# The loop's turn begins one step apart on two engines: ScalarE's with the copy of the third normalised rows, VectorE's with the sum of the exponents

## The chip, the cores and the metric

The kernel runs on one core of one Trainium2 chip. The metric is the device time of one execution in microseconds, as the median of several runs. Beside it stands a trace of one profiled execution, with the start and the length of the instructions of every engine. TensorE is called PE there (its weight loads PEld), VectorE DVE, ScalarE ACT, GpSimd POOL; a q behind a name (ACTq) marks work of that engine's sequencer.

## What is computed

A small vision tower over 128 images of 3 x 64 x 64. Each image becomes 16 patches and one class token, 17 rows of 192 numbers.

```
tokens  = patches @ W + b, with the class token in front
layer 0 = attention with 12 heads of 64, a top-k mask over the keys and softmax,
          then a feed-forward of 512 with quantised inputs and ternary weights
layer 1 = gated linear attention with 12 heads of 16 (elu features, causal sums),
          then a feed-forward of 128 and a norm with gamma and beta
out     = float32 rows, (128, 17, 192)
```

## The kernel before

**Groups and steps.** The 128 images are cut into 19 groups of 7 images, 119 rows each (the last has 2 images). A group passes through some 100 small steps on four engines. At any time seven groups are under way, each at another depth. Every engine has its own program, and the programs meet only through semaphores: a step waits until a count is reached (`wait_ge`), works, and counts up another (`then_inc`). So the order of the steps on each engine is written out by hand, in three lists: `fill`, `steady` and `drain`.

**The loop.** `program` (L379) issues them. The lists `fill` and `drain` are unrolled, with group numbers as constants. `steady` is one round of the pipeline; its numbers say how many groups the step is behind the newest. Two rounds, one for each parity of the buffers, make the body of a real loop, which each engine runs five times (rounds 8 to 17):

```
with eng.Fori(0, (end - first) // 2) as pair:
    for half in range(2):
        for behind, step in steady:
            step(2 * pair + (first + half - behind), (half + behind) % 2)
```

At the end of the body the engine's sequencer adds one to a register and branches back; five passes have one entry, four branches back and one fall out of the loop. In the body a wait compares with a register, so the body also holds register operations (several fused into one are FUSED_REGOPS in the trace). The line of the loop itself is L385. Between two branches back lies a second round without any branch.

**What stands at the seam on ScalarE.** The last step of the round is `a_norm3_T` (a copy by L1302: TensorE's transposed rows of the third norm go from bank_ffn into norm3T). The first is `a_q_1` (L1346, a copy of queries from bank_embed into qkT), then `a_exp` (L1353, the exponentials expd), `a_tanh_par` (L1443), `a_big_in` (L1379, needs quant_in of VectorE), `a_hid1`, `a_int_in` (L1384), `a_q_0` and `a_v0` (L1336, v from bank_att, which frees that bank for TensorE's next transposes, `t_probs2`, L1554 with wide as input).

**What stands at the seam on VectorE.** The last step is `v_shifted` (L892), the first `v_amax_in` (L964, one number a row), then `v_exp_sum` (L898, the sum over expd, which waits for ScalarE's `a_exp`), `v_unit_in` (L969, L970) and `v_quant_in` (L974, L976). TensorE's seam lies between `t_v1` and `t_params`, GpSimd's between `p_feat_k` and `p_wave`; SyncE has a loop of its own for the loads of the images.

Of the kernel before, what the change touches and what calls it, by code (L numbers as in the profile page):

```python
# [110 lines left out]
def build(nc, a, table, out):  # L111
    ctx = ExitStack()
    with ctx:
# [202 lines left out]
        E0, E1 = bank["embed"]  # L316
        A0, A1 = bank["att"]
# [28 lines left out]
        S = {n: sem("s_" + n) for n in step_names}  # L346
# [141 lines left out]
        def _(pool):  # L488
# [147 lines left out]
            def p_rstd4(g, p):  # L636
# [8 lines left out]
                (1, p_rstd2), (4, p_rstd0), (2, p_rstd1), (3, p_h0), (1, p_feat_k), (0, p_h3_beta), (0, p_rstd3), (1, p_wave),  # L645
                (1, p_terms), (1, p_series), (1, p_overlap), (2, p_scaled), (2, p_rms), (1, p_centred_sq), (1, p_den_sq), (1, p_rstd_h),
                (2, p_rstd2), (0, p_rstd4), (5, p_rstd0), (3, p_rstd1), (1, p_rstd3), (2, p_feat_k), (2, p_wave), (2, p_terms),
                (2, p_series), (2, p_overlap), (3, p_scaled), (3, p_rms), (4, p_h0), (2, p_den_sq), (1, p_h3_beta), (2, p_centred_sq),
                (2, p_rstd_h), (3, p_rstd2), (6, p_rstd0), (2, p_rstd3), (4, p_rstd1), (5, p_h0), (1, p_rstd4), (3, p_wave), (3, p_feat_k),
                (3, p_terms), (3, p_series), (3, p_overlap), (4, p_scaled), (6, p_h0), (4, p_rms), (2, p_rstd4), (3, p_den_sq),  # L650
                (2, p_h3_beta), (2, once(wait_late)), (3, p_centred_sq), (3, p_rstd_h), (4, p_rstd2), (7, p_rstd0), (3, p_rstd3),
                (5, p_rstd1), (4, p_feat_k),
# [23 lines left out]
        def _(dve):  # L676
# [454 lines left out]
            def v_result(g, p):  # L1131
# [50 lines left out]
                (0, v_centred), (0, v_den), (0, v_sq_sum), (2, v_h1), (1, v_h2), (1, v_stats2), (1, v_moments2), (3, v_pack1),  # L1182
                (3, v_pack0), (2, v_stats1), (0, v_att1), (1, v_norms2), (4, v_h0), (2, v_moments1), (3, v_top0), (4, v_stats0),
                (4, v_moments0), (3, v_fill0), (3, v_drop0), (3, v_pack3), (4, v_norm0), (3, v_pack2), (2, v_u_in), (0, v_h3), (3, v_top1),
                (1, v_feat_q), (1, v_feat_k), (2, v_umax_in), (3, v_score_sum), (0, v_stats3), (3, v_fill1), (2, v_amax_in),
                (0, v_moments3), (3, v_drop1), (1, v_hidT), (3, v_mix), (0, v_norm3), (3, v_least), (3, v_shifted), (3, v_exp_sum),
                (3, v_exp_inv), (2, v_unit_in), (3, v_probs), (2, v_quant_in), (3, v_wide0), (0, v_out4), (1, v_causal1), (1, v_causal0),
                (2, v_gated), (3, v_wide1), (1, v_causal2), (1, v_v1), (2, v_product), (2, v_umax_out), (2, v_row_gain), (2, v_amax_out),
                (2, v_unit_out), (1, v_num_sum), (2, v_quant_out), (1, v_centred), (0, v_stats4), (3, v_h1), (1, v_den), (1, v_sq_sum),
                (3, v_stats1), (0, v_moments4), (0, v_scaled4), (2, v_h2), (2, v_stats2), (3, v_moments1), (2, v_moments2), (4, v_pack1),  # L1190
                (4, v_pack0), (1, v_att1), (4, v_top0), (2, v_norms2), (5, v_h0), (4, v_fill0), (5, v_stats0), (5, v_moments0),
                (4, v_drop0), (1, v_h3), (4, v_pack3), (4, v_pack2), (5, v_norm0), (4, v_score_sum), (4, v_top1), (3, v_u_in),
                (1, v_stats3), (3, v_umax_in), (4, v_fill1), (1, v_moments3), (4, v_drop1), (0, v_result), (4, v_mix), (1, v_norm3),
                (4, v_least), (4, v_shifted), (2, v_feat_k), (2, v_feat_q), (3, v_amax_in), (2, v_hidT), (4, v_exp_sum), (4, v_exp_inv),
# [356 lines left out]
        def _(pe):  # L1551
# [556 lines left out]
```

How the kernel before makes its waits and increments, by code:

```python
        def late_setup(eng):  # L358
            eng.wait_ge(ready, READY)
            eng.wait_ge(ld_late, 16 * 6)
# [2 lines left out]
        def after(eng, semaphore, count):  # L364
            if not isinstance(count, int) or count > 0:
                eng.wait_ge(semaphore, count)
# [5 lines left out]
            def then(g, instruction):  # L373
                count[0] = count[0] % links + 1
                instruction.then_inc(semaphore, 1)
                eng.wait_ge(semaphore, g * links + count[0])
# [39 lines left out]
        @block.sync  # L416
# [50 lines left out]
            load(ld_att, w_o0[:, :, :], a["L0_attn_w_out"].rearrange("(k p) n -> p k n", p=128))  # L467
            load(ld_att, g_in[:, :], a["L0_ffn_g_in"].partition_broadcast(ROWS))
            load(ld_att, g_out[:, :], a["L0_ffn_g_out"].partition_broadcast(ROWS))
            load(ld_late, w_g1[:, :, :], a["L1_attn_Wb1"].rearrange("(k p) n -> p k n", k=2))
            load(ld_late, gamma[:, :], a["L1_ffn_gamma"].partition_broadcast(ROWS))
            load(ld_late, beta[:, :], a["L1_ffn_beta"].partition_broadcast(ROWS))
            load(ld_late, w1[HALF:HALF + 1, 0, :], row(a["L1_ffn_b1"]))
            for g in range(2, 4):
                load_strips(g, g % 2)
            sp.wait_ge(setup_row, 1)
            load(ld_late, w_qkv1[HALF:HALF + 1, 0, :], b_qkv1[:, :])
            sp.wait_ge(setup_row, 2)
            load(ld_late, w_p1[HALF:HALF + 1, 0, :], b_p1[:, :])
# [48 lines left out]
            def p_h0(g, p):  # L529
                pool.wait_ge(S["norm0"], g + 1)
                if isinstance(g, int) and g == 0:
```

## Time and profile before

| | us |
|---|---|
| median of 3 runs | 590.83 (590.08 to 591.07) |
| span of the profiled execution, first to last instruction | 585.6 |
| TensorE matmul busy in it | 570.0 (97%) |
| VectorE, ScalarE, GpSimd busy | 437.6, 314.5, 304.9 |
| granted TensorE clock, mean | 0.996 |

The profile has the span alone for its own execution; the median of the timed runs lies 5.2 us above it, which is what stands before the first and behind the last instruction. Busy shares say which engine has the most work. They don't say what a late step costs; for that the starts of single instructions in a round have to be compared.

### The profile page before, as it was taken

How to read it: one execution, taken by the hardware profiler on the slowest of the kernel's cores; microseconds unless marked ns; L12 is line 12 of the kernel's file. 1: busy time of each engine (PE TensorE's matmuls, PEld its weight loads, DVE VectorE, ACT ScalarE, POOL GpSimd, SP SyncE). 2: the span in 40 equal slices, each digit the busy share in tenths (PEclk: the TensorE clock that was granted, in tenths of full speed). 3: DMA queues.
4: the chain of work that ended last, by engine and by line, in shares of the span. 5: the costliest groups of instructions: out<-in, count | busy, mean ns of one | idle time of the engine just before them, and what ended most of it. 6: DMA issues, size and time to landing. Idle time of an engine off the chain costs nothing.

```text
span 585.6 us, 15935 instructions
## 1 busy us (share of the span) xinstructions
PE 570.0 (97%) x5261; PEld 453.7 (77%) x5261; DVE 437.6 (75%) x2101; ACT 314.5 (54%) x849; POOL 304.9 (52%) x788
## 2 busy tenths in 40 slices
PE   8999999999999999999999999999999999999996
PEld 5677778887878888889888888888888887766552
DVE  0597586869685979778786979797887878796543
ACT  2253747465655565574738384755657382644420
POOL 2001145455565565565556575756555554855744
PEclk9999999999999999999999999999999999999999
DMA  9730110000100000101000000000000000000000
GB/s 236 184 96 1 27 28 21 25 2 7 50 2 8 7 25 8 31 1 30 18 12 24 6 24 6 24 6 30 0 13 0 6 1 2 8 2 2 7 7 14
DMA packets 11061, 14.69 MB, mean 25 GB/s; under 512 B 2159, under 2 KB 8656, under 8 KB 11016
## 3 DMA queue, kind: packets, MB, share of 16 engines
q1 hardware_dynamic: 8712, 12.44, 8.0%
q10 hardware_dynamic: 2304, 1.67, 1.0%
q8 instruction: 25, 0.41, 0.3%
q14 instruction: 20, 0.16, 0.1%
HBM read 12.44 MB, written 1.67 MB: 24 GB/s over the span
## 4 chain that ended last, share of the span: by engine, by line
PE 86%; DVE 7%; issue 2%; ACT 2%; POOL 2%; POOLq 0%; DVEq 0%; ACTq 0%
PE bank_embed L1729 8%; PE bank_att L1832 6%; PE bank_lin L1910 6%; PE bank_embed L1673 5%; PE bank_embed L1738 5%; PE bank_lin L1934 5%; PE bank_att L1554 5%; PE bank_att L1821 4%; PE bank_att L1688 4%; PE bank_lin L1554 4%; PE bank_att L1559 3%; PE bank_att L1784 3%; PE bank_embed L1554 3%; PE bank_ffn L1554 3%; PE bank_lin L1973 2%; PE bank_lin L1948 2%
## 5 line engine op out<-in xcount | busy, mean ns | idle before, releaser
L522 POOL TENSOR_TENSOR rstd<-spread,minus_half 119x1 f32<-119x1 f32 (+1 forms) x95 | 56.3, 593 | 7.5
L1729 PEld LDWEIGHTS bank_embed<-norm0T,w_qkv 128*128 128x128 f32 x456 | 55.4, 193 | 3.9 <-ACT qkT L1346 1.0
L1729 PE MATMUL bank_embed<-norm0T,w_qkv 128*128 128x119 f32 (+1 forms) x456 | 58.1, 278 | 0.0
L521 POOL TENSOR_TENSOR spread<-moments,gain_eps 119x1 f32<-119x1 f32 x57 | 11.1, 195 | 87.2 <-DVE moments L801 87.2
L522 POOL TENSOR_TENSOR rstd_h<-spread_h,minus_half 119x12 f32<-119x12 f32 x19 | 43.6, 2294 | 1.5
L565 POOL TENSOR_TENSOR feat_k<-feat_qk,consts 128x238 f32<-128x238 f32 (+1 forms) x38 | 23.6, 641 | 38.5 <-DVE feat_qk L1052 38.5
L1832 PE MATMUL bank_att<-w_o,att0T 128*119 128x192 f32 (+1 forms) x228 | 41.6, 329 | 0.2 <-ACT att0T L1374 0.2
L1673 PE MATMUL bank_embed<-w_tok,patchT 128*119 128x192 f32 (+1 forms) x228 | 41.7, 333 | 0.0
L551 POOL TENSOR_TENSOR scaled<-product,g_out 119x512 f32<-119x512 f32 x19 | 25.1, 1319 | 31.9 <-DVE product L990 31.9
L1346 ACT COPY qkT<-bank_embed 128x357 f32<-128x357 f32 (+1 forms) x76 | 33.0, 444 | 10.8 <-PE bank_embed L1738 10.1
L1302 ACT COPY att1T<-bank_lin 96x238 f32<-96x238 f32 (+1 forms) x19 | 6.6, 346 | 59.2 <-PE bank_lin L1554 59.2
L1673 PEld LDWEIGHTS bank_embed<-w_tok,patchT 128*119 128x119 f32 (+1 forms) x228 | 35.6, 179 | 3.0 <-ACT patchT L1320 0.9
L916 DVE TENSOR_TENSOR weightsT<-bank_lin,consts 119x476 f32<-119x476 f32 (+1 forms) x57 | 35.1, 626 | 3.8 <-PE bank_lin L1934 3.8
L1910 PEld LDWEIGHTS bank_lin<-norms2T,w_qkv 97*128 97x128 f32 (+1 forms) x304 | 36.0, 191 | 2.3 <-ACT norms2T L1302 2.2
L1328 ACT COPY norm0T<-bank_embed 128x238 f32<-128x238 f32 (+1 forms) x19 | 6.7, 350 | 57.9 <-PE bank_embed L1554 57.8
L1910 PE MATMUL bank_lin<-norms2T,w_qkv 97*128 97x119 f32 (+3 forms) x304 | 37.5, 277 | 0.0
L831 DVE TENSOR_REDUCE scores<-bank_att 119x51 f32<-119x357 f32 (+1 forms) x76 | 35.9, 507 | 1.9 <-PE bank_att L1784 1.8
L1832 PEld LDWEIGHTS bank_att<-w_o,att0T 128*119 128x119 f32 (+1 forms) x228 | 35.5, 179 | 1.3 <-ACT att0T L1374 0.6
L1361 ACT ACTIVATE wide<-probs,consts 119x68 f32<-119x68 f32 x133 | 35.2, 349 | 0.0
L1738 PE MATMUL bank_embed<-norm0T,w_qkv_rest 64*128 64x119 f32 (+1 forms) x456 | 35.0, 287 | 0.0
L871 DVE MATCH_REPLACE8 kept<-top,scores 119x20 f32<-119x20 f32 x228 | 34.4, 163 | 0.0
L1934 PE MATMUL bank_lin<-feat_qk,feat_k 32*119 32x119 f32 (+1 forms) x456 | 32.6, 274 | 1.4 <-issue 1.3
(255 smaller groups left out, 1567.7 us busy)
## 6 DMA issues: line engine op xcount, KB each, us to landing
strips<-x SPq DMA_DIRECT2D x18, 336.0 KB
out<-result ACTq DMA_DIRECT2D x18, 89.2 KB
w_qkv<-L_attn_w_qkv SPq DMA_DIRECT2D x2, 576.0 KB, 7.0
w_in_raw<-L_ffn_w_in SPq DMA_DIRECT2D x1, 768.0 KB, 11.6
w_tok_raw<-L_tok_W SPq DMA_DIRECT2D x1, 576.0 KB
w_qkv_rest<-L_attn_w_qkv SPq DMA_DIRECT2D x2, 288.0 KB, 8.6
w_o<-L_attn_w_out SPq DMA_DIRECT2D x1, 576.0 KB
w_qkv_raw<-L_attn_Wqkv SPq DMA_DIRECT2D x1, 432.0 KB
```

Source lines behind the costliest of these rows:

```text
L522: pool.tensor_tensor(rstd_out, spread, minus_half[0:ROWS, 0:spread.shape[1]], ALU.pow) \
L831: dve.tensor_reduce(scores[0:r, place:place + 3, TOKENS - 1::-1], parts(src, 3)[0:r, :, 0:r].rearrange("p h (b j) -> p h j b", j=TOKENS), ...
L871: last = dve.match_replace(kept[:, h, :], top[:, h, :], scores[:, h, :], BIG)
L916: dve.tensor_tensor(dst[0:r, :, 0:r], src[0:r, :, 0:r], mask[0:r, 0:r].unsqueeze(1).to_broadcast([r, 4, r]), ALU.mult).then_inc(ready_sem, 1)
L1361: last = act.activation(wide[:, 8:12, b], probs[:, 8:12, :], ACT.Copy, scale=block_mask[:, b * TOKENS:b * TOKENS + 1])
L1554: return pe.transpose(dst, src, identity)
L1673: last = pe.matmul(E0[0:r, 0:EMBED], patchT[:, k, 0:r], w_tok[:, k, :], start=k == 0, stop=k == CHUNKS - 1)
L1729: pe.matmul(parts((E0, E1)[s], 3)[:, j, 0:r], w_qkv0[:, tile * 128:(tile + 1) * 128], norm0T[:, s, 0:r], start=j == 0, stop=False, skip_gr ...
L1738: last = pe.matmul(parts((E0, E1)[s], 3)[:, j, 0:r], w_qkv0_rest[rows, n, j * 128:(j + 1) * 128], norm0T[rows, 1 - s, 0:r], start=False, s ...
L1832: last = pe.matmul(A1[0:r, 0:EMBED], att0T[:, t, 0:r], w_o0[:, t, :], start=t == 0, stop=t == QTILES - 1)
L1910: last = pe.matmul(parts(L1, 4)[:, j, 0:r], w_qkv1[0:rows, k, first:first + 128], norms2T[0:rows, 2 + k, 0:r], start=k == 0, stop=k == 1)
L1934: last = pe.matmul(lin[0:r, lin_column[slot]:lin_column[slot] + r], feat_k[32 * q:32 * q + 32, odd, t, 0:r], feat_qk[32 * q:32 * q + 32, t ...
```

## The change

In the list of ScalarE the step `a_norm3_T` moves from the end of the round to its beginning, one group further behind; the lists before and behind the loop lose and gain one copy of it. In the list of VectorE the step `v_amax_in` moves from the beginning of the round to its end, so that the round begins with `v_exp_sum`. Each engine still executes the same steps in the same order: unrolled, the lists of before and after are equal, for all four engines. What moves is the place in that order where the loop is entered, branches back and is left. The other lists are only wrapped anew.

ScalarE, the ends of the three lists (the rest of the diff is of the same kind):

```
...
-                (7, a_norm0T), (2, a_store), (4, a_exp_qk), (4, a_tanh_hid), (4, a_relu_qk), (3, a_norm3_T),
+                (7, a_norm0T), (2, a_store), (4, a_exp_qk), (4, a_tanh_hid), (4, a_relu_qk),
             ]
             steady = [
-                (1, a_q_1), (2, a_exp), (4, a_tanh_par), (3, a_big_in), (5, a_hid1), (3, a_int_in), (1, a_q_0), (1, a_v0), (3, a_in_T),
...
+                (5, a_norm3_T), (1, a_q_1), (2, a_exp), (4, a_tanh_par), (3, a_big_in), (5, a_hid1), (3, a_int_in), (1, a_q_0), (1, a_v0),
...
```

VectorE, the first line of `steady` and of `drain`:

```
-                (3, v_amax_in), (2, v_exp_sum), (3, v_unit_in), (3, v_quant_in), (2, v_exp_inv), (2, v_probs), (2, v_wide0),
...
+                (2, v_exp_sum), (3, v_unit_in), (3, v_quant_in), (2, v_exp_inv), (2, v_probs), (2, v_wide0), (4, v_causal0), (5, v_out4),
...
-                (15, v_amax_in), (15, v_unit_in), (15, v_quant_in), (16, v_exp_sum), (16, v_exp_inv), (16, v_probs), (13, v_out4),
...
+                (15, v_unit_in), (15, v_quant_in), (16, v_exp_sum), (16, v_exp_inv), (16, v_probs), (13, v_out4), (13, v_stats4),
...
```

The built order on ScalarE at the entry of the loop, before; UNCONDITIONAL_BRANCH is the entry, and the first ISA row behind it is the place to which the branch back returns (ISA rows are fused register operations, names in brackets the semaphores waited for):

```order
L1438 ACTIVATE tanh_hid<-bank_lin 128x119 [waits s_hidT]
L1430 ACTIVATE relu_qk<-bank_lin 128x476 [waits s_feat_k_all,s_feat_q,s_qk1]
L1302 COPY norm3T<-bank_ffn 96x238 [waits s_norm3_turned]
L385 UNCONDITIONAL_BRANCH
L385 ISA
L367 ISA [waits s_qk_done0]
L1346 COPY qkT<-bank_embed 128x357 [waits s_dots]
L1352 REGISTER_ALU
```

The same place after:

```order
L1437 ACTIVATE tanh_hid<-bank_lin 128x119 [waits s_hidT]
L1429 ACTIVATE relu_qk<-bank_lin 128x476 [waits s_feat_k_all,s_feat_q,s_qk1]
L385 UNCONDITIONAL_BRANCH
L385 ISA
L1301 COPY norm3T<-bank_ffn 96x238 [waits s_norm3_turned]
L1343 REGISTER_ALU
L367 ISA [waits s_qk_done0]
L1345 COPY qkT<-bank_embed 128x357 [waits s_dots]
```

The branch target now lies ahead of the copy into norm3T. Between that copy and the one into qkT stay a register operation and the fused one that waits for s_qk_done0. At the other end of the body the branch back (COMPARE_AND_BRANCH) follows the tanh of hid. Before:

```order
L1436 COPY v_raw<-bank_lin 119x192 [waits s_v1,s_hid]
L1438 ACTIVATE tanh_hid<-bank_lin 128x119 [waits s_hidT]
L1302 COPY norm3T<-bank_ffn 96x238 [waits s_norm3_turned]
L385 REGISTER_ALU
L385 COMPARE_AND_BRANCH
L1346 COPY qkT<-bank_embed 128x357 [waits s_dots,s_qk_done0]
```

After:

```order
L1435 COPY v_raw<-bank_lin 119x192 [waits s_v1,s_hid]
L1437 ACTIVATE tanh_hid<-bank_lin 128x119 [waits s_hidT]
L385 REGISTER_ALU
L385 COMPARE_AND_BRANCH
L1301 COPY norm3T<-bank_ffn 96x238 [waits s_norm3_turned]
L1345 COPY qkT<-bank_embed 128x357 [waits s_dots,s_qk_done0]
```

On VectorE at the entry of the loop, before:

```order
L892 TENSOR_TENSOR shifted<-mixed,least 119x204 [waits s_expd,run_v_mix]
L1041 SCALAR_TENSOR_TENSOR hidT<-tanh_hid,bank_lin 128x119 [waits s_tanh_hid]
L958 TENSOR_REDUCE umax_in<-u_in 119x1 [waits run_v_in]
L385 UNCONDITIONAL_BRANCH
L385 ISA
L963 ISA [waits s_rstd1]
L964 TENSOR_SCALAR amax_in<-umax_in,rstd 119x1 [waits run_v_in]
L897 REGISTER_ALU
L898 TENSOR_REDUCE exp_sum<-expd 119x12 [waits s_expd]
```

After:

```order
L891 TENSOR_TENSOR shifted<-mixed,least 119x204 [waits s_expd,run_v_mix]
L1040 SCALAR_TENSOR_TENSOR hidT<-tanh_hid,bank_lin 128x119 [waits s_tanh_hid]
L957 TENSOR_REDUCE umax_in<-u_in 119x1 [waits run_v_in]
L963 TENSOR_SCALAR amax_in<-umax_in,rstd 119x1 [waits run_v_in,s_rstd1]
L385 UNCONDITIONAL_BRANCH
L385 ISA
L897 TENSOR_REDUCE exp_sum<-expd 119x12 [waits s_expd]
L967 ISA
L968 RECIPROCAL ainv_in<-amax_in 119x1 [waits run_v_quant]
```

The amax_in step now stands ahead of the seam, and the first instruction of the body is the sum over expd. One register operation is added ahead of half_c, the second instruction of `v_quant_in`.

## Rows read from the trace of the kernel before

**Rows 1.** First line of the page.

```profile
span 585.6 us, 15935 instructions
```

**Rows 2.** Busy time by round, copy into norm3T to the next; length stands second.

```profile
226.36:253.21 26.85, 26.76 (x264) 22.91 (x263) 22.05 (x109) 16.20 (x45) 15.93 (x41) 1.00 0.06 18
253.21:280.35 27.14, 27.01 (x264) 22.91 (x263) 22.09 (x109) 16.31 (x45) 16.09 (x41) 1.00 0.06 16
280.35:307.19 26.84, 26.76 (x264) 22.90 (x263) 22.06 (x109) 16.21 (x45) 15.93 (x41) 1.00 0.05 16
307.19:334.26 27.07, 26.95 (x264) 22.91 (x263) 22.12 (x109) 16.31 (x44) 16.07 (x41) 1.00 0.05 16
...
361.11:388.19 27.08, 26.96 (x264) 22.91 (x263) 22.11 (x109) 16.31 (x44) 16.07 (x41) 1.00 0.06 16
...
415.04:442.12 27.08, 26.96 (x264) 22.90 (x263) 22.11 (x109) 16.31 (x45) 16.07 (x41) 1.00 0.02 7
442.12:468.96 26.84, 26.76 (x264) 22.91 (x263) 22.06 (x109) 16.20 (x44) 15.90 (x41) 1.00 0.01 3
```

**Rows 3.** ScalarE in time, no branch here: start, length, instruction, idle before.

```profile
226.36 0.35 ACT L1302 COPY norm3T<-bank_ffn 96x238 f32<-96x238 f32 x1 [2.60 <-PE bank_ffn L1554]
226.61 0.46 ACT L1346 COPY qkT<-bank_embed 128x357 f32<-128x357 f32 x1
...
229.19 0.49 ACT L1336 COPY v<-bank_att 119x384 f32<-119x384 f32 x1
```

**Rows 4.** ScalarE in time, round that begins with a branch back.

```profile
253.21 0.35 ACT L1302 COPY norm3T<-bank_ffn 96x238 f32<-96x238 f32 x1 [2.61 <-PE bank_ffn L1554]
253.75 0.46 ACT L1346 COPY qkT<-bank_embed 128x357 f32<-128x357 f32 x1 [0.19 <-issue]
254.10 0.38 ACT L1353 ACTIVATE expd<-shifted 119x204 f32<-119x204 f32 x1
...
255.23 0.46 ACT L1379 ACTIVATE big_in<-u_in,quant_in 119x192 f32<-119x192 f32 x1 [0.35 <-DVE quant_in L974]
...
256.33 0.49 ACT L1336 COPY v<-bank_att 119x384 f32<-119x384 f32 x1
```

**Rows 5.** TensorE weight loads of that round.

```profile
256.14 0.16 PEld L1554 LDWEIGHTS bank_ffn<-ident_b,int_in 119*96 119x96 bf16 x2 [0.19 <-ACT int_in L1384]
...
256.87 0.49 PEld L1554 LDWEIGHTS bank_att<-consts,wide 119*119 119x119 f32 x4 [0.35 <-ACT v L1336]
```

**Rows 6.** Sequencers on the loop line: count, length ns, start us.

```profile
L385 DVEq COMPARE_BRANCH  x1: 63/63/63, 252.8 to 252.8; - x1
...
L385 DVEq FUSED_REGOPS  x1: 63/63/63, 253.2 to 253.2; - x1
...
L385 ACTq COMPARE_BRANCH  x1: 59/59/59, 253.3 to 253.3; - x1
L385 ACTq FUSED_REGOPS  x1: 50/50/50, 253.6 to 253.6; - x1
```

**Rows 7.** ScalarE in time, at the entry of the loop.

```profile
199.35 0.35 ACT L1302 COPY norm3T<-bank_ffn 96x238 f32<-96x238 f32 x1 [1.74 <-PE bank_ffn L1554]
199.61 0.46 ACT L1346 COPY qkT<-bank_embed 128x357 f32<-128x357 f32 x1
```

**Rows 8.** VectorE in time, without branch (226) and with (253).

```profile
226.37 0.20 DVE L964 TENSOR_SCALAR amax_in<-umax_in,rstd 119x1 f32<-119x1 f32 x1
227.37 0.36 DVE L898 TENSOR_REDUCE exp_sum<-expd 119x12 f32<-119x204 f32 x1 [0.80 <-ACT expd L1353]
...
253.38 0.21 DVE L964 TENSOR_SCALAR amax_in<-umax_in,rstd 119x1 f32<-119x1 f32 x1
254.51 0.36 DVE L898 TENSOR_REDUCE exp_sum<-expd 119x12 f32<-119x204 f32 x1 [0.92 <-ACT expd L1353]
```

**Rows 9.** DMA: instruction packets during the loop; landing of the constants.

```profile
q8 instruction: 1, 0.02, 0.0%
...
consts<-constants SPq DMA_DIRECT2D x1, 321.0 KB, 3.5
```

More of the change, by code:

```diff
@@ L644, in _ @@
                 (1, p_scaled), (1, p_rms), (0, p_centred_sq), (0, p_den_sq), (1, once(lambda: pool.wait_ge(ld_att, 48))), (0, p_rstd_h),
[L645 to L652, printed above, removed]
+                (1, p_rstd2), (4, p_rstd0), (2, p_rstd1), (3, p_h0), (1, p_feat_k), (0, p_h3_beta), (0, p_rstd3), (1, p_wave), (1, p_terms),
+                (1, p_series), (1, p_overlap), (2, p_scaled), (2, p_rms), (1, p_centred_sq), (1, p_den_sq), (1, p_rstd_h), (2, p_rstd2),
+                (0, p_rstd4), (5, p_rstd0), (3, p_rstd1), (1, p_rstd3), (2, p_feat_k), (2, p_wave), (2, p_terms), (2, p_series),
+                (2, p_overlap), (3, p_scaled), (3, p_rms), (4, p_h0), (2, p_den_sq), (1, p_h3_beta), (2, p_centred_sq), (2, p_rstd_h),
+                (3, p_rstd2), (6, p_rstd0), (2, p_rstd3), (4, p_rstd1), (5, p_h0), (1, p_rstd4), (3, p_wave), (3, p_feat_k), (3, p_terms),
+                (3, p_series), (3, p_overlap), (4, p_scaled), (6, p_h0), (4, p_rms), (2, p_rstd4), (3, p_den_sq), (2, p_h3_beta),
+                (2, once(wait_late)), (3, p_centred_sq), (3, p_rstd_h), (4, p_rstd2), (7, p_rstd0), (3, p_rstd3), (5, p_rstd1),
+                (4, p_feat_k),
             ]
@@ L1185, in _ @@
[L1185 to L1192, printed above, removed]
@@ new lines, in _ @@
+                (18, v_wide1), (15, v_out4), (16, v_causal0), (15, v_stats4), (16, v_causal1), (18, v_wide0), (15, v_moments4),
+                (17, v_gated), (17, v_product), (16, v_v1), (16, v_causal2), (17, v_umax_out), (17, v_row_gain), (17, v_amax_out),
+                (17, v_unit_out), (17, v_quant_out), (16, v_num_sum), (16, v_den), (16, v_centred), (16, v_sq_sum), (18, v_h1),
+                (18, v_stats1), (15, v_scaled4), (17, v_h2), (18, v_moments1), (17, v_stats2), (17, v_moments2), (16, v_att1),
@@ new lines, in _ @@
+                (17, v_norms2), (15, v_result), (16, v_h3), (16, v_stats3), (16, v_moments3), (18, v_u_in), (18, v_umax_in),
+                (18, v_amax_in), (18, v_unit_in), (18, v_quant_in), (16, v_norm3), (17, v_feat_q), (17, v_feat_k), (17, v_hidT),
+                (16, v_out4), (18, v_gated), (17, v_causal0), (17, v_causal1), (18, v_product), (17, v_v1), (17, v_causal2), (16, v_stats4),
+                (18, v_umax_out), (18, v_row_gain), (16, v_moments4), (18, v_amax_out), (18, v_unit_out), (17, v_num_sum),
@@ new lines, in _ @@
+                (17, zero_products(A0, 3)), (17, t_qk1), (17, t_hid), (16, t_norm3), (16, zero_products(A0, 2)), (16, t_hid1),
+                (17, t_params), (18, t_int_in), (16, t_out4), (18, zero_products(A0, 2)), (18, t_gate), (17, t_lin_first), (18, t_up),
+                (17, zero_products(A0, 6)), (17, t_lin_rest), (17, zero_products(A0, 4)), (17, t_num), (17, zero_products(A0, 3)),
+                (17, t_num_turn), (18, zero_products(A0, 9)), (18, t_int_out), (18, zero_products(A0, 1)), (18, t_down),
@@ new lines, in _ @@
+                (17, zero_products(A0, 8)), (17, t_att1), (17, zero_products(A0, 2)), (17, t_proj1), (18, t_norms2),
+                (18, zero_products(A0, 1)), (18, t_qk1), (18, t_hid), (17, t_norm3), (18, zero_products(A0, 2)), (18, t_params),
+                (18, zero_products(A0, 1)), (18, t_lin_first), (17, t_hid1), (17, zero_products(A0, 1)), (17, t_out4),
+                (18, zero_products(A0, 5)), (18, t_lin_rest), (18, zero_products(A0, 6)), (18, t_num), (18, zero_products(A0, 1)),
@@ L2089, in _ @@
+                (18, t_num_turn), (18, zero_products(A0, 22)), (18, t_att1), (18, zero_products(A0, 1)), (18, t_proj1),
+                (18, zero_products(A0, 11)), (18, t_norm3), (18, zero_products(A0, 1)), (18, t_hid1), (18, zero_products(A0, 1)),
+                (18, t_out4),
             ]
```

176 lines of the change are left out of this document (82 added, 94 removed).

## Prediction

> **What bounds the kernel now.** The span of the profiled execution comes first: 585.6 us [rows 1], 5.2 us under the median of 590.83. Then busy time by stretch, with a cut at every copy into norm3T, once a round [rows 2]. The reader sees two things. TensorE is busy for all but 0.1 us of each round, so TensorE sets the pace and a stall of it is time lost. And the rounds have two lengths, in turn: 26.84 or 26.85 us, and 27.14, 27.07, 27.08, 27.08 us (of the nine rounds seven stand in the rows; the other two are 26.85). The long ones are the rounds in which the engines branch back to the head of the loop, four times in all.
>
> Next, in time, where the difference arises. In a round without a branch ScalarE copies into norm3T at 226.36, into qkT at 226.61 and copies v at 229.19, 2.83 us behind the first [rows 3]. In a round with one the copy into qkT comes at 253.75 instead of 0.25 us behind 253.21, that is 0.29 late, with a gap that the profile calls issue, since nothing is waited for; v comes at 256.33, 3.12 us behind, late by the same 0.29 [rows 4]. It doesn't shrink on the way, as a chain of waits carries it: the exponentials (expd) are next on ScalarE, VectorE's sum waits for them and starts 1.01 us behind norm3T without a branch (227.37 against 226.36) and 1.30 with one (254.51 against 253.21) [rows 8]; quant_in follows the sum, and ScalarE's big_in now waits 0.35 us for it [rows 4]. TensorE ends the chain: 0.19 us idle for int_in and 0.35 us for v, ahead of weight loads that show no such idle time in the other rounds [rows 5].
>
> What is behind the 0.29 us is in the rows of the sequencers. ScalarE's compare-and-branch starts at 253.3 and takes 0.06 us, yet the next record, the fused register operations at the head of the body, starts only at 253.6 [rows 6]: most of the cost is the time until the sequencer has instructions from the branch's target. The branch is reached as soon as the copy into norm3T has started. Nothing ScalarE could have done covers it, since the idle 2.61 us lie *ahead* of that copy, where it waits for TensorE's transposes [rows 4]. VectorE pays about the same, its branch at 252.8 and the next record at 253.2 [rows 6], but only amax_in is late by it: 0.17 us behind norm3T (253.38) where it is 0.01 without a branch (226.37), and then VectorE still idles 0.92 us for expd [rows 8]. So one engine's branch of four is on the path: ScalarE's.
>
> **The change part by part.** *ScalarE's seam goes ahead of the copy into norm3T.* The branch is then reached when tanh of hid has started, at the beginning of the idle 2.61 us, and those 0.5 us (253.21 to some 253.7 now) end some 2 us before the copy can start. Cost there: nothing, covered by the wait for TensorE's transposes; if that cover were under 0.5 us, what exceeds it would come back one for one. Behind the copy two register instructions remain ahead of qkT. Their price is bounded by the entry of the loop, where the move of the counter and both fused operations stand in just that place: 199.35 to 199.61, 0.26 us [rows 7], against 0.25 without any. So they cost 0 to 0.01 us. Above, the bound is what stands between the first fused record and qkT in the long round, 253.6 to 253.75, some 0.15 us, if none of it overlapped with the copy; I take the entry, which has the same instructions in the same place. Gain: 27.14 + 27.07 + 27.08 + 27.08 = 108.37 us become 4 x 26.845 = 107.38, that is 0.99 us less. The upper bound of the gain is this too, as nothing else in a long round is longer; the lower bound is 0.99 - 4 x 0.15 = 0.39 us.
>
> *VectorE's seam goes behind amax_in.* amax_in returns to its place, worth 0.16 us on an engine that then waits. The branch is reached when amax_in has started, 0.02 us behind norm3T; from the branch at 252.8 to the start of amax_in at 253.38 it took 0.6 us to get through branch, head of the body and two fused operations, so the sum could start at about 0.02 + 0.6 = 0.6 us behind norm3T. It waits for expd until 1.01. Cost: nothing, covered by 0.4 us of that wait; without cover each 0.1 us would be 0.4 us in total. Had the seam stayed where it was, the sum would have been ready as well, so this half of the change gains nothing in time either: 0. The register operation added ahead of half_c lies on VectorE behind quant_in, which is the one that ScalarE waits for; at most 0.06 us (a fused record on VectorE [rows 6]), and the order behind it has a later reader only. I take 0.
>
> *The rest.* GpSimd, TensorE and SyncE keep their seams, no DMA and no work is added or removed, and entry and exit of the loop were free before. The sum: -0.99 us, from 585.6 to 584.6 in span and from 590.83 to 589.84, say 589.8 us, 0.17% less. What a measurement of this kernel can tell from no change is about 0.2%, or 1.2 us, so the likeliest result is a true gain just under what can be told.
>
> **A rule and a row.** The exposed part of a branch back is 0.23 to 0.29 us by the rounds' lengths [rows 2], and its own record lasts 0.06 us [rows 6]. The Trainium skill (Advanced Engine Details and Errata, Control Flow Timing) puts a compare-and-branch at about 108 ns; four of them would make an estimate of 0.43 us for the gain, and 590.4 us. The rounds are a measurement of this very thing, so I go by them.
>
> **The rivals.**
> 1. *Only part comes back.* The two register instructions behind norm3T are not hidden: up to 0.15 us each round, a gain of 0.39 us and 590.4 us. For it: 0.15 us do stand between record and copy. Against it: the entry [rows 7].
> 2. *More comes back.* Anything that all engines' branches do together (TensorE's own weight loads following the fetch, GpSimd's chain) would have to sit in the short rounds too to give more; they don't have a branch. What could give more is the execution: the timed runs lie 1.0 us apart (590.08 to 591.07), and 0.99 has only to be read as over 1.18. A larger true gain, such as 0.4 us a branch in executions without a profile, would give 1.6 us and 589.2.
> 3. *The head of the body has to be fetched anew, and it ends on the other side.* The body of the loop now lies one instruction lower in ScalarE's program and two higher in VectorE's. If one end of it came to lie in a part of the program that no longer stays in the engine, each branch would wait for a DMA of instructions. The nearest row to such a price is the landing of the first constants, 3.5 us [rows 9], a far larger transfer, so an upper bound. On VectorE, in place of 0.4 us, the sum would be ready 3.1 us later, at 3.7 instead of 1.01: 4 x 2.7 - 1.0 = 9.8 us more, 600.6. A fetch of 1.0 us would make it 1.2, late by 0.2: 4 x 0.2 - 1.0, still a gain; it decides for slower by 0.2% from a delay of 0.55 us past expd, a fetch of 1.35 us. Against it: during the loop only one packet of instructions moves, at its beginning, and none on the other queue of instructions [rows 9], so before the change every body stays resident, and a shift of one or two instructions meets an edge rarely.
>    The Trainium skill (Runtime: NRT & Kernel Launch, Instruction fetch mechanics) says that a taken branch whose target lies outside the present window of two pages forces a DMA of the target page before execution goes on; by that rule, the trace agrees as far as it goes, since the branches of before fetch nothing.
> 4. *The change does nothing.* The rounds would still alternate and the time stay at 590.8. It needs the 0.29 us to come from another engine's branch that happens at the same time; against it speaks that the first thing late in the long round is ScalarE's qkT, with no wait.
>
> **How the numbers follow.** The forecast, 0.99 us all back, has 0.76; rival 1 has 0.09, rival 2 with a larger true gain 0.05, rival 3 0.06 (0.05 of it slower by over 0.2%, 0.01 within), rival 4 0.04. The forecast's own range is 589.3 to 590.4, as a median of such runs moves by some 0.5 us. A reading of over 0.2% out of a true 0.17% comes by scatter in about one of five: 0.16 of the 0.76. So faster 0.16 + 0.05 = 0.21, slower 0.05, same 0.74. The range of 8 in 10 is 589.0 to 590.7, which takes in rivals 1 and 2 and leaves out the slower one.
>
> **What would show it.** Right: all rounds 26.84 or 26.85 us long; ScalarE's qkT 0.25 us behind norm3T everywhere; the branch records of ScalarE some 2.9 us ahead of norm3T; no idle of TensorE for int_in or v; amax_in 0.02 and the sum 1.01 us behind norm3T. Rival 1 would show qkT at 0.3 to 0.4 after the branch, rival 3 packets of instructions within the loop and a sum that waits for nothing, rival 4 long rounds with qkT in time. The prediction is wrong if the time lies over 590.7 or if a round stays long.

## The result, and the profile after

Compared on one chip, in 22 executions each, the median of after was 587.48 us (586.32 to 591.69) and that of before 590.62 us (587.38 to 594.59): a ratio of 0.9962, interval [0.9946, 0.9978]. That is 3.1 us less where 1.0 was forecast, and it lies below the range. Yet the profiled execution of after has a *longer* span than that of before [rows 1]:

```profile
span 585.9 us, 15935 instructions
```

Both facts have to come out of the same traces. First the loop, where the forecast was made. Busy time of each engine by round, cut at the copies into norm3T as in [rows 2] (length second, granted clock third from the end):

```profile
225.33:252.17 26.84, 26.77 (x264) 22.90 (x263) 22.06 (x109) 16.21 (x44) 15.93 (x41) 1.00 0.06 18
252.17:279.02 26.85, 26.77 (x264) 22.90 (x263) 22.10 (x110) 16.21 (x45) 15.93 (x41) 1.00 0.06 16
...
305.86:332.70 26.84, 26.76 (x264) 22.90 (x263) 22.10 (x109) 16.21 (x44) 15.94 (x41) 1.00 0.05 16
...
413.24:440.08 26.84, 26.76 (x264) 22.90 (x263) 22.12 (x109) 16.21 (x45) 15.95 (x41) 1.00 0.02 7
```

All nine rounds are now 26.84 or 26.85 us; 27.14, 27.07, 27.08 and 27.08 are gone. ScalarE in time, at a branch back, beside [rows 4]:

```profile
249.25 0.32 ACT L1437 ACTIVATE tanh_hid<-bank_lin 128x119 f32<-128x119 f32 x1
252.17 0.35 ACT L1301 COPY norm3T<-bank_ffn 96x238 f32<-96x238 f32 x1 [2.60 <-PE bank_ffn L1553]
252.43 0.46 ACT L1345 COPY qkT<-bank_embed 128x357 f32<-128x357 f32 x1
...
255.00 0.49 ACT L1335 COPY v<-bank_att 119x384 f32<-119x384 f32 x1
```

The copy into qkT stands 0.26 us behind norm3T, where it was 0.54, and v 2.83 us, where it was 3.12. The sequencers on the loop's line, beside [rows 6], show where the branch went: ScalarE's starts 3.1 us ahead of norm3T (2.9 were forecast), about when tanh of hid does. The record behind it is over by some 249.5, before that tanh ends at 249.57, so the idle 2.60 us were hardly needed.

```profile
L385 ACTq COMPARE_BRANCH  x1: 59/59/59, 249.1 to 249.1; - x1
L385 ACTq FUSED_REGOPS  x1: 50/50/50, 249.4 to 249.4; - x1
...
L385 DVEq COMPARE_BRANCH  x1: 63/63/63, 251.9 to 251.9; - x1
L385 DVEq FUSED_REGOPS  x1: 62/62/62, 252.2 to 252.2; - x1
```

VectorE in the same round, beside [rows 8]: amax_in is 0.01 us behind norm3T, and the sum 1.01, still waiting for expd.

```profile
252.18 0.20 DVE L963 TENSOR_SCALAR amax_in<-umax_in,rstd 119x1 f32<-119x1 f32 x1
253.18 0.37 DVE L897 TENSOR_REDUCE exp_sum<-expd 119x12 f32<-119x204 f32 x1 [0.81 <-ACT expd L1352]
```

TensorE's weight loads for int_in and v, beside [rows 5], have no idle time ahead of them:

```profile
255.03 0.16 PEld L1553 LDWEIGHTS bank_ffn<-ident_b,int_in 119*96 119x96 bf16 x2
...
255.54 0.49 PEld L1553 LDWEIGHTS bank_att<-consts,wide 119*119 119x119 f32 x4
```

So the loop gives its 1.0 us. What took it away again in this execution is outside the loop. Two stretches of before (busy time of each engine as above, granted clock third from the end):

```profile
173.00:180.00 7.00, 7.00 (x60) 6.09 (x57) 3.52 (x9) 3.72 (x11) 3.07 (x12) 0.76 0.01 4
...
560.00:572.00 12.00, 11.57 (x107) 6.64 (x107) 4.09 (x19) 2.35 (x10) 5.87 (x24) 1.00 0.00 1
```

and the same of after:

```profile
173.00:180.00 7.00, 6.06 (x64) 5.18 (x60) 5.22 (x10) 4.80 (x13) 4.06 (x14) 1.00 0.06 17
...
560.00:572.00 12.00, 11.95 (x90) 6.20 (x89) 2.95 (x14) 2.00 (x8) 4.33 (x20) 0.72 0.01 1
```

The granted clock has two levels here, 2.4 GHz (1.00) and 1.2 GHz. A mean of 0.76 over 7 us is 3.4 us at the lower one, a mean of 0.72 over 12 us is 6.7. Each execution profiled had none, one or two such falls, and by the starts of the norm3T copies on both sides they can be priced: the fall at 174 us made one stretch 30.98 us instead of 30.01, 1.0 us; the one at 560 made the last two 39.4 instead of 37.0, 2.35 us. The account of the profiled pair is then -0.05 (start) - 0.97 (no fall at 174) - 1.0 (loop) + 2.35 (fall at 560) = +0.3 us. Neither the 587.48 nor the 590.62 can be read from these two traces: the time of an execution is its span plus 1.84 to 1.97 us in every execution that has both, except with the two larger sets of added products of zeros below (up to 2.09 and up to 3.58 us). So before's profiled execution was one of some 587.5 us, at the lower edge of its 587.38 to 594.59.

### The profile page after: what moved, and what is told of

It is laid out like the page before. It is cut to its first block, busy times and chain, and to the rows that moved or that the text cites. A ratio compares the mean times of both kernels' runs of the same rounds, so it can differ in the third digit from the quotient of the medians.

```text
span 585.9 us, 15935 instructions
## 1 busy us (share of the span) xinstructions
PE 570.3 (97%) x5261; PEld 453.6 (77%) x5261; DVE 438.1 (75%) x2101; ACT 314.0 (54%) x849; POOL 304.3 (52%) x788
## 4 chain that ended last, share of the span: by engine, by line
PE 87%; DVE 7%; issue 2%; ACT 2%; POOL 2%; POOLq 0%; DVEq 0%; ACTq 0%
PE bank_embed L1728 8%; PE bank_att L1831 6%; PE bank_lin L1909 6%; PE bank_embed L1672 5%; PE bank_embed L1737 5%; PE bank_lin L1933 5%; PE bank_att L1553 4%; PE bank_att L1820 4%; PE bank_att L1687 4%; PE bank_lin L1553 4%; PE bank_att L1558 3%; PE bank_att L1783 3%; PE bank_embed L1553 3%; PE bank_ffn L1553 3%; PE bank_lin L1972 2%; PE bank_lin L1947 2%
## 5 line engine op out<-in xcount | busy, mean ns | idle before, releaser
L1345 ACT COPY qkT<-bank_embed 128x357 f32<-128x357 f32 (+1 forms) x76 | 32.9, 443 | 10.2 <-PE bank_embed L1737 10.1
```

## The experiments

The theory under test, A in the expectations: the loop gives 1.0 us, and since everything behind it then comes 1.0 us earlier, and the clock's falls don't move along with it, falls near the end become rarer. Its rivals: VectorE's half gives something too; a branch costs more in an ordinary execution than in the profiled one; or the reading is scatter of the falls and only 1.0 us is real. Theory B in the expectations is the first of these and C the second; where falls are covered or moved, C also stands for falls that have no part in the time. A1 and A2 are two forms of A, which the expectations give with their times. "Beside" is the median of before on the same chip in the same comparison; before was 590.50, 590.44, 590.12 and 590.62 in the four (29 to 35 executions each).

### Each half alone

ScalarE's half (the first hunks, with VectorE's lists as before), and VectorE's half (the last, with ScalarE's as before); the lists ahead of and behind the loop go with them, as in after. In this and the other cuts of code, lines are parts of longer lists, and "..." marks what lies between:

```
-                (1, a_q_1), (2, a_exp), (4, a_tanh_par), (3, a_big_in), (5, a_hid1), (3, a_int_in), (1, a_q_0), (1, a_v0), (3, a_in_T),
...
-                (0, a_norm0T), (3, a_exp_qk), (3, a_relu_qk), (3, a_tanh_hid), (4, a_norm3_T),
+                (5, a_norm3_T), (1, a_q_1), (2, a_exp), (4, a_tanh_par), (3, a_big_in), (5, a_hid1), (3, a_int_in), (1, a_q_0), (1, a_v0),
...
-                (3, v_amax_in), (2, v_exp_sum), (3, v_unit_in), (3, v_quant_in), (2, v_exp_inv), (2, v_probs), (2, v_wide0),
...
+                (1, v_mix), (3, v_feat_q), (3, v_feat_k), (1, v_least), (3, v_hidT), (1, v_shifted), (2, v_amax_in),
```

> The change on ScalarE alone: its loop begins with the copy into norm3T, VectorE's seam stays. Theory A (ScalarE's branch back was the only one exposed, 0.99 us in four rounds; the rest of the 3.1 us is where and how often TensorE's clock is at 1.2 GHz): every round of the loop 26.84 us in the trace, and the same gain as the whole change, ratio 0.994 to 0.998. Theory B (VectorE's half carries part of it, since amax_in is early): the gain is smaller than that of the whole change, under 2 us, and long rounds remain. Theory C (a branch costs about 0.8 us in executions without a profile, four of them the whole 3.1 us): ratio 0.9947 too, but then the fastest run too lies 3 us under the fastest of before, where theory A has 1.0 us between the fastest runs, and runs at the same mean clock 1.0 us apart.

> The change on VectorE alone: its loop begins with the sum over expd, ScalarE's seam stays behind the copy into norm3T. Theory A: the rounds with a branch stay at 27.08 to 27.14 us, amax_in comes 0.02 us behind norm3T everywhere, and the time is that of before within 0.5 us, 590.6. Theory B: a part of the 0.99 us comes back and the long rounds get shorter. Theory C as theory A here.

ScalarE's half took 587.11 us (586.53 to 587.92, 6 executions), ratio 0.9946 [0.9927, 0.9965]; VectorE's 590.55 (587.35 to 595.30, 12), ratio 1.0004 [0.9980, 1.0028]. ScalarE in time, with its half alone:

```profile
253.54 0.35 ACT L1302 COPY norm3T<-bank_ffn 96x238 f32<-96x238 f32 x1 [2.61 <-PE bank_ffn L1554]
253.80 0.46 ACT L1346 COPY qkT<-bank_embed 128x357 f32<-128x357 f32 x1
```

and with VectorE's half alone, where the 0.19 us called issue stay and the long rounds are 27.13, 27.07, 27.08 and 27.07:

```profile
253.35 0.35 ACT L1302 COPY norm3T<-bank_ffn 96x238 f32<-96x238 f32 x1 [2.60 <-PE bank_ffn L1554]
253.89 0.46 ACT L1346 COPY qkT<-bank_embed 128x357 f32<-128x357 f32 x1 [0.19 <-issue]
```

Within the intervals the whole effect is ScalarE's, VectorE's is nothing. Both A and C expected that. C also wanted the fastest executions 3 us apart, and they are 1.7 apart (586.53 against 588.24), where A had 1.0. The start has a part in the time too, as a pair with equal falls shows (both 0.72 over 560 to 572): VectorE's half has a span of 588.05 and after 585.92; of the 2.13 us between, 1.2 lie at the start (first norm3T at 115.62 against 114.43) and 1.0 in the loop.

### Falls covered with products of zeros

`zero_products(bank, n)` multiplies zeros n times into a bank that is free at that point. In both kernels, so that TensorE has work where the falls were seen:

```
-  (2, t_out4), (3, t_lin_first)
+  (2, t_out4), (2, zero_products(M0, 5)), (3, t_lin_first)
...
-  (18, zero_products(A0, 1)), (18, t_qk1), (18, t_hid), (17, t_norm3)
+  (18, zero_products(A0, 4)), (18, t_qk1), (18, zero_products(A0, 4)), (18, t_hid), (18, zero_products(A0, 2)), (17, t_norm3)
```

> The kernel before with more products of zeros on TensorE in its two light stretches: 5 ahead of t_lin_first of group 3 (at 171 us of the trace), 3 more ahead of t_qk1 of group 18, 4 behind it and 2 behind t_hid (557 to 561 us). 9 products at the end are about 2.0 us of added work there, hidden in part; the 5 in the fill stand in an idle time of 1.3 us. Theory A: the clock no longer falls in these stretches, so the runs lie close together (within 1 us, mean clock 0.999) at 586.5 to 589.5. Theory C: the scatter has nothing to do with these stretches; the time is 592 to 593 with the same scatter as before.

> The changed kernel with the same added products of zeros. Theory A: 1.0 us (0.8 to 1.2) less than the kernel before with them, median against median, both with little scatter. Theory C: 3 us less than that kernel.

Before with it took 589.09 us (588.02 to 590.85, 12), ratio 0.9981 [0.9965, 0.9997]; after with it 589.06 (587.06 to 592.39, 12), 0.9976 [0.9957, 0.9995]. The medians don't differ, where A expected 1.0 us, nor are the executions as close together as it expected. Of after's, 7 of 12 had a mean clock of 0.992 to 0.996, so falls came elsewhere. The pair is inconclusive as a comparison of medians. Their profiled executions had no fall, and their spans of 586.8 and 585.2 differ by 0.6 at the start and 1.0 in the loop.

### Work added ahead of the end

After with five more products of zeros (0.22 us each, 1.1 us), which puts the end back to where it was in before; and before with eleven (2.4 us). The two second lines are the one kernel's and the other's:

```
-  (18, t_embed), (14, zero_products(E1, 2)), (14, t_att1)
+  (18, t_embed), (14, zero_products(E1, 7)), (14, t_att1)
+  (18, t_embed), (14, zero_products(E1, 13)), (14, t_att1)
```

> The changed kernel with 5 more products of zeros on TensorE early in the drain (7 in place of 2 of group 14, at about 475 us), some 1.1 us of dense work, which puts the light stretch near the end back to where the kernel before has it. Theory A (the change saves 1.0 us in the loop, and by that moves the light stretch near the end against the time at which TensorE's clock is set, which saves 2 us more in many executions): the added 1.1 us cost about 3, median 590.2 to 590.9, nearly no run at a mean clock of 0.999, clocks spread over 0.988 to 0.996 as before. Theory C (each branch back costs about 0.8 us in executions without a profile): 587.5 + 1.1 = 588.6, half of the runs still at 0.999.

> The kernel before with 11 more products of zeros at the same place, about 2.4 us of dense work, which together with its 1.0 us in the loop puts the light stretch 3.4 us behind that of the changed kernel. [...] Theory A: the added 2.4 us cost little or nothing, 589.5 to 591.5, and runs at a mean clock of 0.999 appear, at 589.8 to 590.6. [...]

After with 1.1 us of work more took 590.41 us (588.26 to 593.19, 11), ratio 0.9995 [0.9976, 1.0015]: about 3 us for 1.1. None of its executions had a mean clock of 0.999. Its stretch near the end, where after had 0.72:

```profile
560.00:572.00 12.00, 12.00 (x62) 6.15 (x61) 2.86 (x12) 2.22 (x9) 4.55 (x21) 0.57 0.00 1
```

A expected this: with the loop's gain kept and only the distance undone, the gain beyond the work added is gone. By its median alone the run doesn't show it, since unchanged after took 591.08 us on the same chip in the next comparison (below). What speaks for A is how the executions lie: 3 of 11 are at a clock of 0.991 and 4 at 0.993 with 589.71 to 590.20 us, which is where those of before lie, while unchanged after has hardly any at 0.991 and takes 588.1 at 0.993 (table below). Before with 2.4 us more took 594.02 (589.97 to 595.72, 12), 1.0042 [1.0020, 1.0065]. In 4 of 12 it had a clock of 0.999 and took 589.97 to 590.29; the rest were 593.8 and more. A expected a median of 589.5 to 591.5 and missed; the work alone would have made it 590.6 + 2.4 = 593.0. So work in this place can also bring executions without a fall behind the start, as A has it, but only in a third of them.

### One fall covered, and before unchanged

Before with the five products of the fill alone, and before once more:

```
-  (2, t_out4), (3, t_lin_first)
+  (2, t_out4), (2, zero_products(M0, 5)), (3, t_lin_first)
```

> The kernel before with 5 more products of zeros in the light stretch of the fill alone (171 us). It tells how much of the 3 us is the fall of the clock at 174 us, which the profile of before had and that of after had not. Theory A1 (the end alone matters): 590.5 as before. Theory A2 (the fall in the fill is part of it, since executions of before at 0.991 and 0.996 have it): the runs at 0.991 and 0.996 turn into 0.993 and 0.999, about 1.0 us less, median 589.6. Theory C: 590.6.

> The kernel before once more, unchanged, for a second profile: its first one was of an execution near the lower end (585.6 us of span, one fall of the clock at 174 us). Theory A: a usual execution at 590 to 591 us has the same rounds of 26.84 and 27.08 us in the loop, no gap longer than in the first profile, and the rest of its time in stretches at 1.2 GHz near the end. Theory C: the rounds with a branch are some 0.8 us longer than the others in an execution at 590.6 us.

The first took 592.89 us (589.79 to 595.18, 10), ratio 1.0037 [1.0016, 1.0059], where 1.1 us were added; neither form of A nor C gave this, and why it is slower stays open. Its three executions at 0.991 and 0.993 took 589.79 to 590.70, those at lower clocks up to 595.18. Before once more took 590.80 (588.98 to 592.66, 12), 1.0007 [0.9993, 1.0020]. Its profiled execution is the valuable one, since at 591.96 us it is an ordinary one. Two of its rounds:

```profile
253.89:281.02 27.13, 27.00 (x265) 22.90 (x264) 22.31 (x112) 16.20 (x45) 16.11 (x40) 1.00 0.05 16
...
307.86:334.94 27.08, 26.96 (x265) 22.90 (x265) 22.28 (x112) 16.20 (x45) 16.08 (x40) 1.00 0.06 16
```

They are as long as in [rows 2]. A branch doesn't cost more in an ordinary execution; rival C falls.

### Other places near the end, and after unchanged

Two products of zeros inside the last group's `t_qk1`, in both kernels; after without its two products of zeros behind `t_embed`; and after once more:

```
+                    if j == 1 and isinstance(g, int) and g == GROUPS - 1:
+                        multiply_zeros(A0, 2)
...
-  (18, t_embed), (14, zero_products(E1, 2)), (14, t_att1)
+  (18, t_embed), (14, t_att1)
```

> The changed kernel with 2 products of zeros (0.43 us of dense work) put into the middle of the 16 narrow products of t_qk1 of group 18, the lightest stretch near the end. Theory A (the scatter of the changed kernel, 586.3 to 591.7, is a fall of the clock in that stretch or none): the executions at 590 to 592 get fewer or vanish, median 587.0 to 587.6, the best at 586.8. Theory C (the fall has no part in the time of most executions): 587.9, with the scatter kept.

> The kernel before with the same 2 products of zeros in t_qk1 of group 18. Theory A: runs at 0.996 to 0.999 appear, the median falls below that of before by 0.5 to 2 us in spite of the added 0.43 us, and against the changed kernel with the same products at the same mean clock lies 1.0 us (0.8 to 1.2). Theory C: 591.0 and 3 us over its partner.

> The changed kernel without the 2 products of zeros of group 14 in the drain, 0.43 us less of dense work, so that the light stretch comes earlier by that much. With theory A the median need not fall by 0.43 us: executions without a fall would be at 586.0 to 586.7, and how many have none moves with the position; I expect 586.9 to 588.5, a majority undisturbed. Theory C: 587.05 to 587.1 with the distribution of the changed kernel moved by 0.4.

> The changed kernel once more, unchanged, for a second profile and more executions beside before on this chip. Theory A: its fastest executions at 0.999 lie at 586.3 to 587.1, the median at 587 to 588.5, and the profile has nine rounds of 26.84 us. Theory C: likewise, but with runs of one clock 3 us apart from those of before.

| | median (lowest to highest) of 12 | ratio |
|---|---|---|
| after_split2 | 587.78 (585.80 to 591.89) | 0.9966 [0.9937, 0.9995] |
| before_split2 | 588.10 (586.54 to 594.29) | 0.9973 [0.9947, 0.9999] |
| after_minus2 | 587.36 (586.45 to 591.70) | 0.9968 [0.9941, 0.9996] |
| after_again | 591.08 (585.50 to 591.76) | 1.0001 [0.9980, 1.0022] |

Two products inside the light stretch of before, 0.43 us of work and nothing else changed, took its median down by 2.0 us, with 7 of 12 executions under 589 us where before beside it had 5 of 34. That is what A expected (0.5 to 2 us), and a sign that this stretch costs time in an ordinary execution, though the interval nearly reaches 1. In after the same edit changed little: 3 of 12 stayed at 591.65 to 591.89, where A expected fewer, and its median of 587.78 is 0.3 us under that of before with it, not 1.0. The median of after_minus2 lay where A had it, within 586.9 to 588.5.

The last row overturned the reading so far: the unchanged kernel of after, in another comparison, was no faster than before, where A expected a median of 587 to 588.5. Its twelve executions are 2 at 585.50 and 586.75 and 10 at 590.27 to 591.76, against 14 of 22 in the lower group at first. Its profiled execution is the lowest of them, and beside that of before_again it shows both groups' whole distance. Before again, cut at norm3T copies, from the start to the first, the loop, and two stretches behind it:

```profile
0.00:115.34 115.34, 111.28 (x901) 82.68 (x902) 75.35 (x366) 53.29 (x132) 29.38 (x91) 1.00 0.31 79
198.55:468.13 269.58, 268.44 (x2631) 228.96 (x2630) 221.34 (x1083) 162.51 (x440) 160.78 (x403) 1.00 0.05 14
493.66:521.42 27.76, 26.71 (x254) 21.33 (x253) 21.60 (x118) 14.82 (x43) 16.02 (x39) 0.94 0.02 5
542.96:583.86 40.90, 40.51 (x265) 20.64 (x263) 17.28 (x60) 8.85 (x29) 22.43 (x63) 0.87 0.03 10
```

After again, cut at the same copies:

```profile
0.00:115.18 115.18, 111.15 (x901) 82.63 (x902) 75.39 (x366) 53.27 (x132) 29.39 (x91) 1.00 0.31 79
198.38:466.96 268.58, 267.61 (x2631) 228.95 (x2630) 221.32 (x1083) 162.10 (x440) 160.15 (x403) 1.00 0.05 14
492.49:518.81 26.32, 25.42 (x254) 20.12 (x253) 21.61 (x119) 14.71 (x44) 16.01 (x39) 1.00 0.02 5
540.34:577.37 37.03, 36.26 (x265) 18.70 (x263) 17.39 (x60) 8.74 (x29) 22.40 (x63) 1.00 0.04 11
```

The same products between the same copies (the counts agree), and 0.16 + 1.00 + 1.44 + 3.87 = 6.5 us between them, which is the whole of 591.96 against 585.50. Only the second term is the change; the last two stand where the clock's mean is 0.94 and 0.87.

### The shares once more, and both kernels with more of the falls covered

The products of the section on covered falls, with three more in the drain, in both kernels; after a third time; ScalarE's half a second time:

```
-  (14, t_out4), (18, t_q_rest)
+  (14, t_out4), (14, zero_products(M0, 3)), (18, t_q_rest)
```

> The changed kernel with products of zeros in all its light stretches: those of the keep pair (5 at 171 us, 3, 4 and 2 around t_qk1 of group 18) and 3 more behind t_out4 of group 14 at 495 us, where an execution of before fell at 504 us and where the keep pair stayed light. Some 2.2 us more work than the changed kernel. Theory A: mean clock 0.999 to 1.0 in nearly all executions, 587.5 to 589.5, and 1.0 us (0.7 to 1.3) under its partner. Theory C: 3 us under its partner.

> The kernel before with the same products of zeros. Theory A: nearly all executions at 0.999 to 1.0, 588.5 to 590.5. Theory C: 592 to 593 with scatter.

> The changed kernel a third time, unchanged. Theory A: two groups of executions again, 585.5 to 588 and 590 to 592, with the share of the lower one anywhere between 2 and 10 of 12, so a median of either 587 or 591. If the share belonged to the kernel it would be about half again.

> ScalarE's half of the change a second time, unchanged. It is the whole of the change in effect, so theory A expects the same two groups as for the changed kernel in this measurement, with about its share (the first time 6 of 6 were in the lower group). Theory B (VectorE's half matters): it stays in the lower group while the changed kernel doesn't.

Before covered in this way took 589.99 us (588.63 to 591.08), with a mean clock of at least 0.997 in every execution; after 589.04 (588.26 to 591.61), 5 of 12 at 0.992 to 0.996. Ratios 0.9982 [0.9965, 0.9999] and 0.9979 [0.9960, 0.9999]. The medians are 0.95 us apart, as A has it; the means are only 0.1 apart (589.77 and 589.65), since after fell more often here. So the pair fits the loop's 1.0 us but doesn't measure it. After a third time: 588.42 (586.47 to 592.06), 0.9967 [0.9939, 0.9994]. ScalarE's half again: 588.38 (586.98 to 591.65), 0.9968 [0.9948, 0.9989]. In both 7 of 12 lie in the lower group.

**All executions together.** With ScalarE's seam moved and nothing added (after three times, ScalarE's half twice) there are 64 executions, mean 588.91 us; with the seam where before has it (before, and VectorE's half) there are 177, mean 590.61. That is 1.7 us, of which the loop is 1.0. Run by run the mean lies 2.1, 3.6, 0.0, 1.6 and 1.4 us below that of before beside it, so it isn't shown that the gain in the mean is more than the loop's. By mean clock (executions at other values left out, 10 and 3):

| mean clock | seam as before, of 155 with a clock (median) | moved seam, of 64 (median) |
|---|---|---|
| 0.999 | 1 (586.92) | 24 (median 586.82) |
| 0.996 | 10 (587.44) | 0 |
| 0.993 | 53 (589.95) | 12 (588.11) |
| 0.991 | 37 (590.60) | 1 (590.14) |
| 0.988 | 44 (591.13) | 24 (591.17) |

An execution without a fall behind the start occurs in 1 of 155 with the old seam and in 24 of 64 with the moved one, and in each of the three comparisons that have clocks for both seams the moved one has more of them (4 of 6 against none of 41, 2 of 12 against 1 of 34, 7 of 24 against none of 35). The median of after jumps with its share: 14 of 22, 6 of 6, 2 of 12, 7 of 12, 7 of 12 lay below 589, where before beside them had 3 of 22, 1 of 29, 5 of 34 and, for the last two, 3 of 35. At one clock the two seams are 0.1, 1.8 and 0.0 us apart (0.999, 0.993, 0.988), not 1.0 as A expected: the same mean clock doesn't mean the same start, as the pair of VectorE's half and after showed. No kernel tried is shown to beat after: after_minus2 has the same ratio within its interval.

## Why the prediction was wrong

**What bounds the kernel.** Right. TensorE sets the pace, one engine's branch of four was on the path, and it was ScalarE's: its half alone takes all long rounds away, VectorE's half alone none.

**ScalarE's seam, -0.99 us.** Right in place and size. Loop to loop it is 269.58 against 268.58 us. The two register instructions behind norm3T cost 0.01 us a round, as the entry of the loop had shown [rows 7]; rival 1 needed qkT at 0.3 to 0.4 and it stands at 0.26. The branch and the record behind it were over before the idle 2.60 us began, so it cost nothing.

**VectorE's seam, 0.** Right: amax_in at 0.01, the sum at 1.01 us behind norm3T, with 0.81 us of wait left; ratio 1.0004 alone.

**The step that failed: "The rest", put at nothing.** The sum takes the loop's 0.99 us off the span and off the median alike, 585.6 to 584.6 and 590.83 to 589.84, and counts the time outside the loop as constant, since "no DMA and no work is added or removed". It is not constant: falls of TensorE's clock cost 1.0, 1.4, 2.35 or 3.9 us each, the start varies by up to 1.7 us (first norm3T at 114.43 to 116.09), and a gain in the loop shifts where the rest stands against the falls. Of the 3.1 us between the medians the loop is 1.0; the other 2.1 are how many executions had which falls. The size of that part is in good measure luck of the first comparison: over all executions it is 0.7 in the mean, and in the comparison of after_again it undid the loop's gain. What hid the step was the 5.2 us between span and median, taken for "what stands before the first and behind the last instruction". Only 1.84 to 1.97 us stand there; the other 3.3 were the difference between this execution, with one fall of 3.4 us at 174 us, and the usual ones. The forecast's own range of 589.3 to 590.4, from "a median of such runs moves by some 0.5 us", came from three runs within 1.0 us; over the repeats the medians with the moved seam went from 587.11 to 591.08.

**The rivals.** Rival 2 had the right side and named a part of it ("what could give more is the execution"), but put it into a dearer branch, which the ordinary execution of before_again rules out. Rival 3: no round is longer, no packet of instructions moves between 252 and 466 us in the trace of after, and the sum keeps its wait. Rival 4: the long rounds are gone. No rival let the clock outside the loop give or take, though the mean granted clock of 0.996 stood in the table of before and the fall at 174 us could be read from its trace.

**The two rules cited.** The estimate of 0.43 us from the Trainium skill (Advanced Engine Details and Errata, Control Flow Timing) would have been too small: the rounds gave 1.0 us for four branches, against 0.04 to 0.06 us for each branch's own record on ScalarE. The one on taken branches (Runtime: NRT & Kernel Launch, Instruction fetch mechanics) didn't come to matter, as the trace agrees: no round is longer.

**Which executions fall near the end.** The clock's rise to 2.4 GHz comes at another time in each execution. The first 21 products of zeros take 6.11 us in that of after, with the rise at 4.1 us,

```profile
1.20 6.11 PE L1558 MATMUL bank_lin<-zeros 128*128 128x512 bf16 x21 [1.20 <-DVE zeros L685]
```

6.87 us in that of after_again, with the rise at 5.6,

```profile
1.20 6.87 PE L1558 MATMUL bank_lin<-zeros 128*128 128x512 bf16 x21 [1.20 <-DVE zeros L685]
```

and 7.41 in that of ScalarE's half, with the rise at 6.7:

```profile
1.20 7.41 PE L1559 MATMUL bank_lin<-zeros 128*128 128x512 bf16 x21 [1.20 <-DVE zeros L686]
```

By the traces' record of the granted clock, eight of the nine falls near the end begin 556.4 us behind the rise, wherever the program stands then. So one can ask how far behind the copy into norm3T of group 16 (at 540 to 545 us, the last one ahead of the light stretch) that point lies. In all 18 profiled executions:

| the point behind the copy, us | executions (rise, us) | near the end |
|---|---|---|
| 15.7 to 18.0 | before_plus11 (4.1), before_split2 and before (3.9) | no fall at the point; all three had one at 174 us |
| 19.1 to 19.4 | after_plus5 (4.2), before_again (5.9), before_fill5 (4.7), act_only_again (4.2) | fall of 10.2 us |
| 20.1 to 20.5 | after (4.1), after_third (4.6), after_split2 (4.9), dve_only (6.5) | fall of 6.8 us |
| 21.4 to 21.9 | act_only (6.7), after_again (5.6), after_minus2 (6.8) | none |
| 19.1 to 20.3, with products around `t_qk1` | before_keep (4.8), after_keep (4.3), before_dense (6.7), after_dense (7.2) | none |

The ninth fall, 10.2 us in before_plus11, began 559.8 us behind the rise and 19.1 us behind the copy. So a fall came where such a point met one stretch of the program, and none came in the four executions where that stretch was filled with products of zeros (the two inside `t_qk1` in after_split2 were not enough). A microsecond less in the loop puts the point a microsecond further behind the copy: the three executions of the moved seam with a rise from 5.6 us on then pass the stretch, where the old seam met it with rises at 6.5 and 5.9 (this one set back 1.4 us by its fall at 504 us), and that with a rise at 4.1 meets it, where before at 3.9 stayed short of it. That is A's mechanism, and it also fits the 0.996 row of the table, which the moved seam doesn't have. It was read from the traces afterwards and not forecast, and only these 18 executions have a trace in which it can be seen.

**What stays open.** What sets the time of the rise (3.9 to 7.2 us), and with it the share of lower executions from one comparison to the next (14 of 22, then 2 of 12, for one kernel), wasn't controlled. Open too is what gave the fall at 504 us in before_again and after_dense.

## What to carry to other kernels

A branch back cost 0.23 to 0.29 us a time behind ScalarE's longest wait and nothing in front of it, so it is worth looking on each engine whether the seam of the loop stands behind a wait that it could stand ahead of. Before a span of one profiled execution is turned into a median, subtract the two: if more than the fixed part (here 1.9 us) is left, the profiled execution may not be the usual one, and the granted clock by stretch says which parts of the program differ. Where several executions fall into groups, as at 586.8, 588.1 and 591.2 us here, compare the shares over repeats or the same stretch in two traces; one median can move by more than the change. And a gain in one place can decide by its shift alone whether a light stretch further on meets a fall of the clock.

## What the runs showed of the hardware

TensorE's clock went to its lower level in the middle of a program in which TensorE was 97% busy. Ahead of the fall at 560.5 us in after it was working without a gap, at narrow products (most of them of 34 columns, group 18), as its rows in time show:

```profile
557.45 1.97 PE L1909 MATMUL bank_lin<-norms2T,w_qkv 97*128 97x34 f32 x16
559.35 0.84 PE L1896 MATMUL bank_lin<-w_qkv,norms2T 97*34 97x192 f32 x4
560.12 0.80 PE L1899 MATMUL bank_lin<-norms2T,w_g 96*128 96x34 f32 x4
```

Between the start and the last few microseconds, the stretches at the lower level that the 18 profiled executions had lasted 3.4, 6.8 or 10.2 us, and cost 1.0 to 1.4, 2.35 and 3.9 us. They began at one of few distances behind the clock's rise: 170.7 us (three falls), 498.3 (two), 556.4 (eight) and 559.8 (one). A branch whose record is 59 ns long (at 253.3 us in before, at 249.1 in after) kept ScalarE from its next instruction for 0.29 us more than without it, and none of this was left in the lengths of the rounds once it lay ahead of a wait.
